# Two tiles of expert 0 computed from five of eight groups while the rest is routed

## The diff under test

Groups 0 to 4 are routed right after the attention loop's last turn, ahead of the values of groups 6 and 7; positions of expert 0 in the other three groups begin at 256 or later (`early_rows_full`), so its first two tiles are made of early groups alone. These two tiles are gathered from an own DRAM tensor (`rows_early`, without gates; the parts of it that hold other groups get rows that are never used), and they are computed while groups 5 to 7 are routed. The gate is written beside the row in the on-chip buffer, and whole rows are stored with it, in two parts; the gates of tiles 0 and 1 are gathered later. The third tile's list is one column of its own, the full lists come after tile 1, and the loop begins at tile 3. The unused matmuls are gone. Buffers of the two stages no longer share memory where both are alive. The core of the diff:

```diff
-    PARTS = ((0, NG - 1), (NG - 1, NG))
+    EARLY_GROUPS = 5
+    EARLY_TILES = 2
+    LC = COLS - EARLY_TILES
+    PARTS = ((0, EARLY_GROUPS), (EARLY_GROUPS, NG))
+    NA, NB = (B * (end - first) for first, end in PARTS)
+    EARLY_ROUNDS = ((0, 3), (3, EARLY_GROUPS))
     ROUNDS = ((0, 3), (3, 6), (6, NG))
-    UNUSED = (3, 3, 7)
-    UNUSED_RANKS = 11
-    UNUSED_COLUMNS = (1, 6)
...
+            sp.wait_ge(piece_loaded, 16)
+            for g in range(EARLY_GROUPS, NG):
+                unread = staging[:, 0:B * KEPT].rearrange("p (b c) -> p b c", b=B)
+                sp.dma_start(rows_early_groups[g], unread).then_inc(early_stored, 16)
+            for g in range(EARLY_GROUPS):
                 sp.wait_ge(rstd2_ready, g + 1)
-                sp.dma_start(rows_groups[g, :, :, 0:KEPT], x_all[:, g, :, 0:KEPT]).then_inc(first_stored if g < FIRST else rows_stored, 16)
-            sp.wait_ge(gate_ready, 1)
-            with nc.allow_non_contiguous_dma(reason="one gate per row"):
-                for b in range(B // 2):
-                    sp.dma_start(rows_gate[b], gate[:].rearrange("p (s b o) -> p s b o", b=B, o=1)[:, :, b]).then_inc(gate_stored, 16)
-
-            for p in range(PIECES, E * PIECES):
...
+            load(PIECES)
+            load(PIECES + 1)
+            for part, (first_group, end_group) in enumerate(PARTS):
+                sp.wait_ge(gate_ready, part + 1)
+                sp.wait_ge(rstd2_ready, end_group)
+                for g in range(first_group, end_group):
+                    sp.dma_start(rows_groups[g], x_all[:, g, :, 0:ROW]).then_inc(rows_stored, 16)
+            for p in range(PIECES + 2, E * PIECES):
+                load(p)
...
+            def gather_early(t):
+                pool.indirect_dma_start(x_sorted[:, 0:KEPT], None, rows_early,
+                                        bass.IndirectOffsetOnAxis(ap=idx_gather[:, t:t + 1], axis=0),
+                                        bounds_check=N - 1, oob_is_err=False).then_inc(gathered, 16)
+
+            def gather_gates(t):
+                pool.indirect_dma_start(gate_rows[t][:], None, rows,
+                                        bass.IndirectOffsetOnAxis(ap=idx_gather[:, t:t + 1], axis=0),
+                                        bounds_check=N - 1, oob_is_err=False).then_inc(gates_gathered[t], 16)
...
+            first_tokens(0)
+            pool.wait_ge(early_stored, 16 * NG)
+            pool.wait_ge(lists_ready, 1)
+            gather_early(0)
+            norm2(NG - 2)
+            pool.wait_ge(xnorm_ready, 1)
+            pool.wait_ge(res_ready, 1)
+            gather_early(1)
+            norm2(NG - 1)
+            first_tokens(1)
+            pool.wait_ge(rows_stored, 16 * NG)
+            pool.wait_ge(lists_ready, 4)
+            gather_rows(2, idx_gather[:, 2:3])
+            gather_gates(0)
+            gather_gates(1)
+            low_second(0)
+            scatter(0, out_tile, idx_scatter[:, 0:1])
+            pool.wait_ge(lists_ready, 7)
+            gather_rows(3, idx_gather[:, 3:4])
+            low_second(1)
+            gather_rows(4, idx_gather[:, 4:5])
+            scatter(1, out_last, idx_scatter[:, 1:2])
+            low_second(2)
...
+            gate_exps(0)
+            high_second(0)
+            half_stats(SHARED)
             norm(0)
             residual_copy(0)
             x_high(0)
-
-            def tile(t, start):
-                gate_half(t, 0, start)
-                if start:
-                    act.wait_ge(tab_psum, 1)
-                    nc.scalar.copy(tables[:], ps_p[0:4, 0:P]).then_inc(tables_ready, 1)
+            gate_exps(1)
+            gate_half(0, 0)
+            norm(1)
+            residual_copy(1)
+            gate_half(0, 1)
+            x_high(1)
+            h_high(0, 0)
+            gate_half(1, 0)
+            h_high(0, 1)
+            high_second(1)
+            norm(2)
+            residual_copy(2)
+            gate_half(1, 1)
+            h_high(1, 0)
+            h_high(1, 1)
+            x_high(2)
+            gate_half(2, 0)
+            norm(3)
+            residual_copy(3)
+            act.wait_ge(tab_psum, 1)
+            nc.scalar.copy(tables[:], py[0:4, 0:P]).then_inc(tables_ready, 1)
+            act.wait_ge(up_psum[1], 3)
+            x_high(3)
+            gate_half(2, 1)
+            h_high(2, 0)
+            high_second(2)
+            h_high(2, 1)
+            act.wait_ge(tables_ready, 1)
...
+            for i in range(NG):
+                mask_and_max(i)
+                if i >= 2:
                     invert_sums(i - 2)
                     add_attention(i - 2)
...
+                nc.vector.tensor_scalar(x_all[:, first_group:end_group, :, KEPT],
+                                        recip[:, at].rearrange("p (g b) -> p g b", b=B),
+                                        tanh_g[:, 1:2], None, ALU.mult).then_inc(gate_ready, 1)
...
+                if part == 0:
+                    nc.vector.tensor_tensor(out=carry[:], in0=cum_et[:, :, n - 1], in1=early_rows_full[:], op=ALU.max)
...
+            choose(0)
+            invert_sums(NG - 2)
+            positions(0, ps_s[0])
+            dve.wait_ge(first_token_ready, 1)
+            first_columns(early_hot[:], slice(0, EARLY_GROUPS), 0, EARLY_TILES)
+            for first_group, end_group in EARLY_ROUNDS:
+                slots(first_group, end_group)
+            gates(0)
+            dve.wait_ge(early_lists_psum, 1)
+            early = slice(0, EARLY_TILES)
+            gather_indices(ps_xt[0][:, early], early)
+            scatter_indices(ps_xt[0][:, early], early, 1)
+            add_attention(NG - 2)
+            stats2(NG - 2)
+            invert_sums(NG - 1)
+            add_attention(NG - 1)
+            stats2(NG - 1)
+            nc.vector.memset(bounds[:, 0:1], 0.0)
+            x_low(0)
+
+            choose(1)
+            gates(1)
+            positions(1, ph[1])
+            multiply(0, 0)
+            dve.wait_ge(first_token_ready, 2)
+            first_columns(third_hot[:], slice(0, NG), EARLY_TILES, 1)
+            slots(*PARTS[1])
+            x_low(1)
+            multiply(0, 1)
+            h_low(0, 0)
+            dve.wait_ge(third_list_psum, 1)
+            third = slice(EARLY_TILES, EARLY_TILES + 1)
...
+            columns(0)
+            columns(1)
+            multiply(1, 1)
+            columns(2)
+            h_low(1, 0)
+            finish_early(0, out_tile, py)
+            h_low(1, 1)
+            x_low(2)
...
+            finish_early(1, out_last, pa[1])
+            multiply(2, 0)
+            x_low(3)
+            multiply(2, 1)
+            h_low(2, 0)
+            h_low(2, 1)
...
+            def count_ranks(part, ranks):
+                first_group, end_group = PARTS[part]
+                n = (end_group - first_group) * B
+                hot = onehot[:, :, first_group * B:end_group * B]
+                pe.wait_ge(onehot_ready, part + 1)
+                mm(ranks[:, 0:E * n], ones[:], hot, start=True, stop=True)
+                mm(ranks[:, E * n:2 * E * n], not_before[:], hot, start=True, stop=True).then_inc(ranks_psum, 1)
...
-            pe.wait_ge(w_ready, 1)
-            unused(UNUSED_RANKS)
-            for r in range(len(ROUNDS)):
+            pe.wait_ge(consts_ready, 4)
+            pe.wait_ge(x_logits_ready, NG)
+            count_ranks(0, ps_s[0])
+            attend(NG - 2)
+            for r, groups in enumerate(EARLY_ROUNDS):
                 pe.wait_ge(hot_ready, r + 1)
-                last = list_round(r, ps_s[0][:, 0:MIN_TILES], first_hot)
-                if r == len(ROUNDS) - 1:
-                    last.then_inc(first_lists_psum, 1)
-                unused(UNUSED[r])
-            for r in range(len(ROUNDS) - 1):
-                pe.wait_ge(hot_ready, len(ROUNDS) + r + 1)
-                list_round(r, ps_o[1][:, 0:COLS], col_hot)
-                unused(UNUSED_COLUMNS[r])
+                last = list_round(groups, ps_xt[0][:, 0:EARLY_TILES], early_hot, EARLY_GROUPS)
+            last.then_inc(early_lists_psum, 1)
+            attend(NG - 1)
...
+            pe.wait_ge(x1_ready, NT - 3)
             transpose_x(0)
-            pe.wait_ge(hot_ready, 2 * len(ROUNDS))
-            list_round(len(ROUNDS) - 1, ps_o[1][:, 0:COLS], col_hot).then_inc(lists_step, 1)
             pe.wait_ge(w_ready, PIECES)
-            pe.wait_ge(lists_ready, 1)
+            pe.wait_ge(pos_ready, 1)
+            pe.wait_ge(lists_ready, 3)
             up(0, 0, 0)
+            pe.wait_ge(half2_ready, 1)
+            up_products(0, 1, 0, range(3))
+            count_ranks(1, ph[1])
+            up_products(0, 1, 0, range(3, 3 * DC)).then_inc(up_psum[1], 1)
+            transpose_x(1)
+            transpose_h(0, 0)
+            pe.wait_ge(hot_ready, len(EARLY_ROUNDS) + 1)
+            list_round((0, NG), py[:, 0:1], third_hot, NG).then_inc(third_list_psum, 1)
+            up(1, 0, 0)
+            pe.wait_ge(pos_ready, 2)
+            transpose_h(0, 1)
```

(202 more changed lines are left out.)

448 lines of the change are left out of this document (166 added, 282 removed).

## The computation

```python
x = x + tanh(g_xattn) * attention(layernorm(x), ctx, mask)      # softmax over 77 keys, W1 W2 projections
h = layernorm(x)
route = softmax(h @ router_w + router_b)                        # 8 experts
max_prob, max_ind = max(route), argmax(route)
for e in range(8):
    a, g = split(h @ w1[e], 2)                                  # w1[e]: 256 x 2048
    y = silu(a) * g @ w2[e]                                     # w2[e]: 1024 x 256
    out = where(max_ind == e, y, out)
x = x + tanh(g_ffn) * out * max_prob
```

## The kernel as it stood

| | |
|---|---|
| time, median of three runs | 435.07 us (434.46 to 436.21) |
| the profiled execution, its span | 433.3 us |
| TensorE busy in the span | 407.2 us (94%) |
| VectorE, ScalarE, GpSimd busy | 196.2, 211.6, 239.7 us |
| TensorE's granted clock from 56.0 to 66.0 us | 0.63 |
| from 66.0 to 71.8 us | 0.50, busy 1.06 of 5.80 us |
| from 71.8 to 82.5 us | 0.82, busy 9.53 of 10.70 us |
| from 82.5 to 88.3 us | 1.00, busy 3.30 of 5.80 us |
| from 98.24 to 107.74 us, one tile | 1.00, busy 9.50 of 9.50 us |

### Profiler output for the unedited kernel

One profiled execution on the slowest core, in us unless ns is written; L12 is line 12 of the kernel. 1 busy time (PEld: TensorE's weight loads), 2 busy tenths in 40 slices (PEclk: granted clock), 3 DMA queues, 4 the chain that ended last, 5 costly groups with the idle time before them and its releaser, 6 DMA issues.

```text
span 433.3 us, 10048 instructions
## 1 busy us (share of the span) xinstructions
PE 407.2 (94%) x2508; PEld 353.3 (82%) x2509; DVE 196.2 (45%) x469; ACT 211.6 (49%) x456; POOL 239.7 (55%) x316
## 2 busy tenths in 40 slices
PE   8989985799999999999999999999999999999990
PEld 8788863578888888888888888888888888888880
DVE  2899988633433343333334333333333343433340
ACT  2788651066635556565533456455535653333330
POOL 2587984117755777778832278557723885222321
PEclk9999975999999999999999999999999999999995
DMA  7953245735330344433340033303330000100010
GB/s 197 353 180 110 98 149 99 111 125 193 144 121 24 123 139 163 166 132 121 121 133 25 24 115 133 121 19 121 138 117 24 28 24 24 31 30 16 24 37 11
DMA packets 29851, 44.02 MB, mean 102 GB/s; under 512 B 8377, under 2 KB 25581, under 8 KB 27791
## 3 DMA queue, kind: packets, MB, share of 16 engines
q1 hardware_dynamic: 22015, 34.44, 24.3%
q0 software_dynamic: 3456, 9.11, 6.5%
q10 hardware_dynamic: 4368, 0.34, 1.1%
HBM read 35.44 MB, written 8.83 MB: 102 GB/s over the span
## 4 chain that ended last, share of the span: by engine, by line
PE 80%; DVE 7%; DMA 5%; ACT 2%; issue 2%; POOL 1%; ACTq 1%; POOLq 0%; DVEq 0%
PE pa L1205 23%; PE pg L1205 23%; PE py L1223 22%; PE ph L1215 7%; DVE x_all L824 2%; DMA residual_rows<-gate 2%; PE px L1190 2%; DMA gates_in<-in_g_ffn 2%; DVE bn L833 2%; PE ps_o L1126 1%; DVE masked L805 1%; DMA x_sorted<-residual_rows,idx_gather 1%; DMA out<-out_tile,idx_now 1%; DVE neg_max L810 1%; ACT staging L598 0%
## 5 line engine op out<-in xcount | busy, mean ns | idle before, releaser
L521 POOL TENSOR_TENSOR w_lo<-staging,w_hi x84 | 105.7, 1287 | 6.7 <-ACT w_hi L735 4.1
L989 DVE TENSOR_TENSOR ht_lo<-ph,ht_hi 128x512 fp32r<-128x512 f32 x70 | 48.4, 692 | 133.7 <-ACT ht_hi L707 133.7
L707 ACT CAST ht_hi<-ph 128x512 fp32r<-128x512 f32 x70 | 41.1, 587 | 118.8 <-PE ph L1215 85.4
L1223 PE MATMUL py<-w_hi,ht_hi 128*128 x272 | 78.7, 289 | 0.0
L1223 PE MATMUL py<-w_lo,ht_hi 128*128 x272 | 75.9, 279 | 0.0
L1223 PE MATMUL py<-w_hi,ht_lo 128*128 x272 | 75.8, 279 | 0.0
L510 POOL DMA_INDIRECT out<-out_tile,idx_now x34 | 34.6, 1019 | 73.3 <-DVE out_tile L997 73.0
L1205 PE MATMUL pa<-w_hi,xt_hi 128*128 (+1 forms) x140 | 58.2, 416 | 0.4 <-ACT xt_hi L674 0.3
L477 POOL DMA_INDIRECT x_sorted<-residual_rows,idx_now x34 | 35.6, 1048 | 38.7 <-ACT residual L695 21.1
L1205 PE MATMUL pa<-w_lo,xt_hi 128*128 (+1 forms) x140 | 55.6, 397 | 0.0
L1205 PE MATMUL pg<-w_hi,xt_hi 128*128 (+1 forms) x140 | 55.5, 396 | 0.0
(11 more groups left out here) (202 smaller groups left out, 645.6 us busy)
## 6 DMA issues: line engine op xcount, KB each, us to landing
staging<-in_L_ffn_w SPq DMA_DIRECT2D x24, 1024.0 KB
residual_rows<-x_all SPq DMA_DIRECT2D x8, 516.0 KB, 4.1
x_all<-in_x SPq DMA_DIRECT2D x8, 512.0 KB, 10.1
x_sorted<-residual_rows,idx_now POOLq DMA_INDIRECT x34
out<-out_tile,idx_now POOLq DMA_INDIRECT x34, 2.5
w_in<-in_L_xattn_W SPq DMA_DIRECT2D x2, 256.0 KB, 4.6
ctx_in<-in_ctx SPq DMA_DIRECT2D x1, 308.0 KB
mask_in<-in_fside_1xSxS ACTq DMA_DIRECT2D x1, 308.0 KB, 11.5
```

The source lines that it names most:

```text
L521: lo = nc.gpsimd.tensor_tensor(out=w_lo[:, bass.ds(dst + q * QW, QW)], in0=staging[:, bass.ds(src + q * QW, QW)], in1=w_hi[:, bass.ds(dst ...
L707: nc.scalar.copy(ht_hi[:, j], ph[j][:]).then_inc(hhi_ready[j], 1)
L989: nc.vector.tensor_tensor(out=ht_lo[:, j], in0=ph[j][:], in1=ht_hi[:, j].bitcast(FP32), op=ALU.subtract).then_inc(hlo_ready[j], 1)
L1223: last = mm(into[:, 0:D], ht[:, j, c * P:(c + 1) * P], w[:, bass.ds(slot + (DC * PW + (j * HC + c) * D), D)], start=j == 0 and n == 0, sto ...
```

## Measured

The kernel now needs 2.1% more time.

The kernel after takes 444.35 us (median of four runs, 443.98 to 444.97), the kernel before 434.87 us on the same chip; the ratio is 1.0211, with a 95% interval from 1.0176 to 1.0246. The change makes the kernel about 2% slower.

The account below looks back on a forecast made before the run. TensorE is full in the tile loop, so only the stretch from attention to the first expert product can pay: a 12 us lead less 9.8 us put between tiles leaves 2.2 us gain, 432.8 us, in 428.0 to 438.5.

Parts of the forecast that it names:

- a lead of 12 us for tile 0: Between attention and the first expert product: tile 0 starts near 76 us instead of 88.26, 12 us earlier.
- 9.8 us put between the tiles: Tiles 0 to 2: half-clock first products, added lists and TensorE's waits total 9.8 us against the lead.
- Early routing: VectorE after group 5 (60.0 us) routes five groups at once; the first gather is issued near 69.5 us.
- The first gather: Ahead of tile 0: needs 3.75 us; from its issue to the product took 6.6 us before.
- Half clock for the first products: First products, with the filler (eleven took 4.94 us) gone, run at half clock themselves: 2.4 us.
- The lists of the third tile and of the columns: Between tiles: 64 products each at up to 0.07 us, about 4.7 us net.
- TensorE's wait for the ranking of the last groups: Between the first tiles: TensorE waits some 2 us while VectorE ranks the last groups.
- expert 0 holds more than three tiles: Tile 3: expert 0 seems to exceed three tiles, so neither another tile nor a wait for expert 1's weights.
- 0.7 us of waiting at this place, for a gather: Tile 3: 0.7 us for its gather, whose list comes late.
- The strongest way to slower: Tiles 0 and 1: VectorE's last-group routing starves TensorE, clock stays half, another 6 us, 439 us; slower overall 0.27.

## Review

### Why the prediction was wrong

The forecast was 432.8 us, from a lead of 12 us for tile 0 less 9.8 us put between the tiles. Measured were 444.35 us, from a lead of 8.15 us less 17 us. So the lead was 3.9 us too high, and what stands against it 7.2 us too low.

The main cause: the work that the change moved between the first tiles makes TensorE wait there, and most of these waits are paid again at half clock. From tile 0's first product to the loop the kernel after needs 42.95 us, the kernel before 26.00. Of the 17 us of growth, 7.1 are waits, some 7 (an estimate from lengths and clock) are three stretches at a granted clock of 0.51 to 0.53, and 2.8 are list products. The largest single piece is one instruction: VectorE's second column comparison took 5.79 us instead of 0.48, since GpSimd's four subtractions (4.98 us) ran beside it. It cost TensorE 3.35 us of waiting and 3.0 us of half clock behind that. With the subtractions moved elsewhere and nothing else changed, the comparison took 0.48 us and the tile loop started 6.2 us earlier in the profiled execution; this kernel and four with one more edit each had medians of 440.2 to 441.6 us, 2.8 to 4.1 us less than the kernel after, still 1.0 to 1.9% over the kernel before. So this piece is shown to be about 3 to 6 us of the loss of 9.5; the rest is read from the trace.

Point by point:

- Early routing: the first gather was to be issued near 69.5 us. It was issued at 68.73. This step held, by the durations of the same instructions before.
- The first gather was priced at the 3.75 us that it took before. It took 9.10 us, and this is the first step that failed: tile 0 started at 80.1 us, not 76. Before, the gather ran after all stores; now the second weight piece of expert 1 and the stores of rows with gates go out from just ahead of it, and the DMA engines are busy from 67 to 79 us (a share of 1.05 at 292 GB/s). With the second weight piece and the row stores waiting for it, the gather took 3.2 us; with the weight piece held back (and the subtractions moved) but not the stores, 8.7. The Trainium skill, "DMA: Bandwidth & Descriptors", section "Issuing engines are not separate DMA queues", says that DMAs of all issuing engines run on the same 16 DMA engines and interleave; the three durations agree with it.
- The lead was counted in full, as if nothing behind tile 0 waited for anything else. With the gather sped up, by holding the stores back, tile 0 started at 74.4 us, and the kernel took 448.3 us: tile 2 needs rows with gates, the stores of these were pushed back, its gather went out at 99.8 us, and TensorE stood for 7.3 us. In this kernel a lead counted only up to the next point that waited for something else; what it is worth with the stores in place was not measured.
- Half clock for the first products, as the fillers are gone, was priced at 2.4 us. For tile 0 the size was right (2.5 us), but the forecast let the clock rise once and stay. It fell again behind the waits of 1.14 and 0.63 us and behind the wait of 3.35 us, and cost 1.6 and 3.0 us more by the same estimate. With fillers put back ahead of tile 0 (and the subtractions moved) the first four of its products ran at full clock and the next eight at half; 3.4 us of waiting lay between fillers and tile.
- The lists of the third tile and of the columns were priced at 4.7 us net and took 2.8: at up to 0.07 us a product was over-priced, as the 32 products of each list came 0.03 and 0.05 us apart. TensorE's wait for the ranking of the last groups was priced at 2 us and took 1.8; that held.
- VectorE held up by GpSimd was not in the sum: this is the largest step that failed, 3.35 us of waiting and 3.0 of half clock put at nothing. Before, there was no such pair: the column comparisons ran at 80 to 83 us, where GpSimd had no subtraction; its next one came at 99. In the new order `low_second(0)` runs beside `columns(1)`. The Trainium skill, "SBUF — State Buffer", section "Who interferes with whom", says that a VectorE instruction with two inputs in SBUF contends with a GpSimd instruction that reads SBUF, and that the order of issue decides which of the two is blocked. On the pair the trace agrees: the comparison has both inputs in SBUF and took 5.79 us, while VectorE's multiplications and subtractions with one input in PSUM keep their 0.69 us beside the same GpSimd work all through the loop. The order it does not bear out by the recorded starts, which are rough on GpSimd: the comparison's is 99.45 us, that of GpSimd's first subtraction 99.90, and yet the comparison was held.
- That expert 0 holds more than three tiles, so that TensorE would not wait for expert 1's weights, was wrong. Tile 3 is expert 1's: TensorE waited 2.0 us at the loop's start for the low half of its second weight piece. The forecast had 0.7 us of waiting at this place, for a gather. The cause is again the new order: GpSimd makes this half behind its issue of tile 3's gather, which waits for the full lists until 116.26 us. Before, the half was done by 112.7 us, ahead of tile 3's first product at 114.3.
- The strongest way to slower, half clock through tiles 0 and 1 and 439 us, named the kind of loss but too little of it, and put it down to VectorE's routing; that cost 1.8 us of waiting, while the longest wait behind tile 0's start came from GpSimd holding VectorE.

What stays open: the executions of one kernel with the subtractions moved spread over 2.2 to 4.0 us (438.5 to 442.8 in all). Neither delaying weight loads nor putting ScalarE's silu ahead of its norm took the spread away. The profiled executions of these kernels differ in two places: the first gather took 8.7 to 10.6 us, and behind the 2 us wait at the loop's start the clock fell in two of five, whose rest of the kernel took 1.5 us longer. Both may be sources; no run isolates them, and what decides whether the clock falls there is open. What the half clock of tile 0 is worth by itself was not isolated either.

### What to carry to other kernels

Work pulled ahead into a busy stretch must be priced with what runs beside it there: look up which transfers and which GpSimd instructions the new order puts next to each moved instruction, rather than taking its old duration. Where TensorE's order is fixed, follow the lead through to the first instruction that waits for something unmoved; only what is left there is a gain. A wait in the middle of products can cost about as much again at half clock: here 1.8 us of waiting cost 1.6 more and 3.35 us cost 3.0 more, by estimate, while a wait of 2 us cost nothing more in some executions and 1.5 us in others.

### What the runs showed of the hardware

- VectorE was held not for one GpSimd instruction but for a run of four, 1.25 to 1.31 us each: its comparison, recorded from 99.45 us, ended at 105.24 us, GpSimd's last subtraction at 104.88. With the first gather sped up the same happened to the third comparison (0.37 us alone): it took 3.54 us and ended at 108.79, GpSimd's run at 108.54.
- TensorE's clock fell to half after idle times of 1.14 and 0.63 us close together, and after one of 3.35 us, in a stretch that had just been at full clock. After one of 1.9 to 2.1 us, at the loop's start, it fell in three of seven profiled kernels and stayed at 1.00 in four.
- A gather of 128 rows took 3.2 us with the row stores held back and 8.7 to 10.6 us beside the stores of 2.6 MB of rows, with or without a weight load of 1 MB.
